# A graph-attention kernel on one core: the first layer's products in three half-precision parts, and who copies what

## The diff under test

**Half-precision parts.** ScalarE now writes the transposed tile as fp16 (`xp(t)[:, 0]`), and VectorE writes what is left, PSUM minus that, as a second fp16 (`low`); both lie where x lay. `rstd` carries a factor HSCALE and the weights a factor WSCALE; both are divided out later. W and Wa are split likewise (`weights_out`). A product of a tile is twelve fp16 matmuls of 512 columns (high x high, high x low, low x high, over four blocks) in place of four fp32 ones.

**Scores.** They are twelve small matmuls a tile with the tile as the stationary side, straight into a 128x512 bank for all tiles. The 16x512 copies and the 32 small transposes are gone; two transposes make the rows for `s_rows`.

**Order on VectorE.** In the opening, `low` of one tile and the statistics of a tile two batches ahead take turns. `coefficients` has five operations, not six. Of the mask work only casts 0 and 1 stay ahead of the product loop; casts 2 to 15 stand in it, two in each three tiles, and ScalarE does the stages. `value` is one instruction of 1024 columns. VectorE copies the first four transposed weight blocks of the fused weights after `value(29)`; ScalarE did it before.

```diff
-            for n in range(2 * MA + 3):
+            for n in range(3):
                 if n == 2:
                     sp.wait_ge(w_ps, 3)
                 load_half(sp, n)
-            sp.wait_ge(sT_ready, NT // SB)
-            sp.dma_start(s_rows.rearrange("b h i -> h b i"), ds_T[H:2 * H, :].rearrange("h (b i) -> h b i", b=NB)).then_inc(s_out, 16)
-            for n in range(2 * MA + 3, 2 * KB + 2):
+            sp.wait_ge(sT_ready, 1)
+            sp.dma_start(s_rows.rearrange("h b (t c) -> (h b t) c", c=P).rearrange("(a p) c -> p a c", a=2),
+                         s_T.rearrange("p (a c) -> p a c", a=2)).then_inc(s_out, 16)
+            for n in range(3, 2 * KB + 2):
...
+            def low(t):
+
+                dve.wait_ge(h0T_ready, t + 1)
+                nc.vector.tensor_tensor(xp(t)[:, 1, :], PS[:, B_T + t % 4, :], xp(t)[:, 0, :], ALU.subtract).then_inc(h0L_ready, 1)
+
+            def weights_out(k0, n):
+
+                dve.wait_ge(w_ps, n + 1)
+                bank = PS[:, B_M:B_M + 2, :]
+                nc.vector.tensor_scalar(WT[:, k0:k0 + 2, 0, :], bank, WSCALE, None, ALU.mult).then_inc(w_high, 1)
+                dve.wait_ge(w_high, n + 1)
+                nc.vector.scalar_tensor_tensor(out=WT[:, k0:k0 + 2, 1, :], in0=bank, scalar=WSCALE, in1=WT[:, k0:k0 + 2, 0, :],
+                                               op0=ALU.mult, op1=ALU.subtract).then_inc(w_copied, 1)
...
+            for b in range(1, NX):
+                for t in range(b * XQ, (b + 1) * XQ):
+                    low(t)
+                    if b + 2 < NX:
+                        tile_statistics(t + 2 * XQ)
+                if b + 2 < NX:
+                    variances0(b + 2)
+                    coefficients(b + 2)
...
+            nc.vector.tensor_scalar(d_s[:], PS[:, B_S, :].rearrange("p (t h) -> p t h", t=NT), 1.0 / (HSCALE * WSCALE), None,
+                                    ALU.mult).then_inc(ds_ready, 1)
             dve.wait_ge(ds_ready, 1)
+            nc.vector.tensor_copy(s_cols, s_v).then_inc(ds_ready, 1)
...
-                for s in range(2):
-                    last = nc.vector.tensor_tensor(val[:, t % 2].rearrange("p (h s d) -> p h s d", h=H, s=2)[:, :, s, :],
-                                                   PS[:, B_H + t % NH, :].rearrange("p (h d) -> p h d", h=H),
-                                                   bpm[:, t, :, s:s + 1].to_broadcast([P, H, D]), ALU.mult)
-                last.then_inc(val_ready, 1)
+                nc.vector.tensor_tensor(val[:, t % 2].rearrange("p (h s d) -> p h s d", h=H, s=2),
+                                        PS[:, B_H + t % NH, :].rearrange("p (h d) -> p h d", h=H).unsqueeze(2).to_broadcast([P, H, 2, D]),
+                                        bpm[:, t].unsqueeze(3).to_broadcast([P, H, 2, D]), ALU.mult).then_inc(val_ready, 1)
...
             for t in range(NT):
                 value(t)
-                if t < 2 * (KB - MA) - 4:
-                    stage(2 * MA + 4 + t)
-                    if 2 * MA + 6 + t < 2 * KB:
-                        cast(dve, 2 * MA + 6 + t)
+                if t == NT - 3:
+                    for n in range(FC):
+                        dve.wait_ge(fused_ps, n + 1)
+                        nc.vector.tensor_copy(WpT[:, n, :], PS[:, B_F + n % 4, :]).then_inc(fused_copied, 1)
+                if t % 3 < 2 and t // 3 + 1 < KB:
+                    cast(dve, 2 * (t // 3 + 1) + t % 3)
                 if t >= 1:
                     rest(t - 1)
...
             for t in range(NT):
                 high(t)
-            for n in range(FIRST_LATE):
+                if t % 3 < 2 and t // 3 < KB:
+                    n = 2 * (t // 3) + t % 3
+                    act.wait_ge(packed, n + 1)
+                    dst, src = packed_words(n)
+                    nc.scalar.activation(dst, src, ACT.Copy).then_inc(stage_ready, 1)
+            act.wait_ge(fused_copied, FC)
+            for n in range(FC, FIRST_LATE):
                 fused_out(act, n)
...
-            def scores(q):
-                pe.wait_ge(h0T_ready, SB * (q + 1))
-                if q >= 2:
-                    pe.wait_ge(sT_ready, q - 1)
-                rows = xts(q * SB, SB)
+            def scores(t):
+                pe.wait_ge(h0L_ready, t + 1)
                 for k in range(FC):
-                    last = nc.tensor.matmul(PS[0:2 * H, B_S + q % 2, :], Wa[:, k, :], rows[:, :, k * P:(k + 1) * P],
-                                            start=k == 0, stop=k == FC - 1)
-                last.then_inc(sT_ps, 1)
+                    for hp, wp in ((0, 0), (0, 1), (1, 0)):
+                        last = nc.tensor.matmul(PS[:, B_S, t * 2 * H:(t + 1) * 2 * H], xp(t)[:, hp, k * P:(k + 1) * P], Wa[:, k, wp, :],
+                                                start=t == 0 and k == 0 and hp == wp, stop=k == FC - 1 and hp == 1, skip_group_check=True)
+                if t == NT - 1:
+                    last.then_inc(sT_ps, 1)
...
             for t in range(NT):
                 product(t)
-                if t < 2:
-                    mask_tile(MA + t)
-                elif t % 2 == 0 and t // 2 + 1 < KB - MA:
-                    mask_tile(MA + t // 2 + 1)
+                if t % 3 == 2 and t // 3 < KB:
+                    mask_tile(t // 3)
```

More of the change, by code:

```diff
@@ L291, in build @@
         bpm = carve(NT, H, 2)
-        Wa = carve(FC, 2 * H)
+        Wa = carve(FC, 2, 2 * H, dt=FP16)
         a_col = carve(2, FC)
@@ L432, in link, with tile_statistics, variances0 @@
                 dve.wait_ge(norm_ready, step[0])
[L434 to L439 removed]
+            def tile_statistics(t):
+                if t % XQ == 0:
+                    dve.wait_ge(x_in[t // XQ], 16)
+                nc.vector.bn_stats(stats[:, t, :], xt(t)).then_inc(stats_done, 1)
+            def variances0(b):
                 for i in range(XQ):
@@ L525, in first_vector @@
             nc.vector.tensor_scalar(negd_j[:], d_v, -1.0, None, ALU.mult).then_inc(bias_set, 1)
-            stage(2 * MA)
-            cast(dve, 2 * MA + 2)
-            stage(2 * MA + 1)
-            cast(dve, 2 * MA + 3)
+            cast(dve, 1)
+            dve.wait_ge(ds_ps, 1)
+            nc.vector.tensor_copy(s_T, PS[:, B_ST, 0:2 * P]).then_inc(sT_ready, 1)
             chained = [0]
@@ L543, in first_vector @@
             chain(nc.vector.scalar_tensor_tensor(out=c_x, in0=t_i, scalar=SLOPE, in1=lk, op0=ALU.mult, op1=ALU.subtract))
-            stage(2 * MA + 2)
-            cast(dve, 2 * MA + 4)
             dve.wait_ge(exp_done, 2)
@@ L548, in first_vector @@
             chain(nc.vector.tensor_scalar(bm, bm, VSCALE * LSCALE, None, ALU.mult))
-            stage(2 * MA + 3)
-            cast(dve, 2 * MA + 5)
             def den_rest(s):
@@ L684, in product @@
                 for k in range(FC):
-                    last = nc.tensor.matmul(PS[:, B_H + t % NH, :], xt(t)[:, k * P:(k + 1) * P], WT[:, k, :],
-                                            start=k == 0, stop=k == FC - 1)
+                    for hp, wp in ((0, 0), (0, 1), (1, 0)):
+                        last = nc.tensor.matmul(PS[:, B_H + t % NH, :], xp(t)[:, hp, k * P:(k + 1) * P], WT[:, k, wp, :],
+                                                start=k == 0 and hp == wp, stop=k == FC - 1 and hp == 1)
                 last.then_inc(h_ps, 1)
@@ L714, in first_tensor @@
                     transposes(t + 2)
-                if t % SB == SB - 1:
-                    scores(t // SB)
-                if t >= NT - 4 * MA + 3 and t % 4 == 3:
-                    mask_tile((t - (NT - 4 * MA + 3)) // 4)
-            pe.wait_ge(sT_ready, NT // SB)
-            for t in range(NT):
-                last = nc.tensor.transpose(PS[:, B_DS, t * 2 * H:(t + 1) * 2 * H], ds_T[:, t * P:(t + 1) * P], identf[0:2 * H, 0:2 * H])
+                scores(t)
+            pe.wait_ge(ds_ready, 2)
+            for a in range(2):
+                last = nc.tensor.transpose(PS[:, B_ST, a * P:(a + 1) * P], s_flat[:, a * P:(a + 1) * P], identf[:])
             last.then_inc(ds_ps, 1)
```

88 lines of the change are left out of this document (39 added, 49 removed).

## What the kernel has to compute

```python
h = jnp.maximum(_layernorm(x, axis=-1), 0.0)
h = (h @ W.T).reshape(n, 8, 64)                    # first product
e_src = jnp.einsum('nhd,hd->nh', h, a_src)         # scores
e_dst = jnp.einsum('nhd,hd->nh', h, a_dst)
e = leaky_relu(e_src[:, None, :] + e_dst[None, :, :], 0.2)
alpha = softmax(where(adj + I > 0, e, -inf), axis=1)
x = x + jnp.einsum('ijh,jhd->ihd', alpha, h)
# second layer: mean over neighbours, three dense products, relu
```

## Where the time went without the edit

| | us |
|---|---|
| median of three executions (1787.53 to 1793.53) | 1787.6 |
| the profiled execution | 1791.72 |
| its span, first to last instruction | 1789.8 |
| PE busy | 1740.0 (97%) |
| DVE busy | 1509.6 (84%) |
| ACT busy | 1184.4 (66%) |
| first product starts / ends on PE | 73.8 / 197.3 |
| first matmul of the rounds | 239.09 |

### One profiled run, no edit

How to read it: one execution, slowest core, us unless ns; L and a number is a source line. 1 busy time by engine, 2 the same in 40 slices (tenths; PEclk the granted TensorE clock), 3 DMA queues, 4 the chain that set the end, 5 groups by cost and what they waited for, 6 DMA issues and landing times.

```text
span 1789.8 us, 48761 instructions
## 1 busy us (share of the span) xinstructions
PE 1740.0 (97%) x20864; PEld 1321.2 (74%) x20864; DVE 1509.6 (84%) x1888; ACT 1184.4 (66%) x1451; POOL 51.1 (3%) x83
## 2 busy tenths in 40 slices
PE   6999999999999999999999999999999999999998
PEld 3444479999999999999999999984444444444443
DVE  6797489999999999999999999976775866767764
ACT  5434489999989999899999999967776100011000
POOL 0023100000000000000000000000000000000000
PEclk9999999999999999999999999999999999999999
DMA  8598446555474555655552653316555443444420
GB/s 285 194 305 285 144 166 214 163 180 163 140 287 157 174 170 163 238 192 169 174 169 81 230 184 107 98 31 191 179 186 137 136 105 102 117 117 117 109 72 29
DMA packets 190898, 289.06 MB, mean 162 GB/s; under 512 B 80376, under 2 KB 113400, under 8 KB 181592
## 3 DMA queue, kind: packets, MB, share of 16 engines
q1 hardware_dynamic: 172728, 244.62, 43.7%
q0 software_dynamic: 9360, 34.87, 5.7%
q10 hardware_dynamic: 8720, 8.41, 1.4%
HBM read 219.50 MB, written 68.35 MB: 161 GB/s over the span
## 4 chain that ended last, share of the span: by engine, by line
PE 76%; DVE 18%; issue 4%; ACT 2%; DMA 0%; DVEq 0%; ACTq 0%; SPq 0%
PE PS L1014 39%; PE PS L1373 21%; PE PS L1311 6%; PE PS L685 5%; DVE arena L914 4%; DVE arena L920 4%; PE PS L669 2%; DVE arena L898 2%; DVE arena L194 2%; PE PS L262 2%; PE PS L205 1%; DVE region L1072 1%; DVE arena L1203 1%; DVE arena L927 1%; PE PS L1299 1%
## 5 line engine op out<-in xcount | busy, mean ns | idle before, releaser
L1014 PE MATMUL PS<-arena 128*128 128x130 f16 (+1 forms) x16384 | 942.6, 221 | 10.0 <-issue 5.2
L1014 PEld LDWEIGHTS PS<-arena 128*128 128x128 fp8e4 x16384 | 934.5, 98 | 11.3 <-issue 11.3
L840 ACT ACTIVATE arena<-arena,bias_j 128x1024 fp8e4<-128x1024 f32 x768 | 808.1, 1142 | 6.0 <-DVE arena L914 5.2
L914 DVE TENSOR_TENSOR arena<-arena,region 128x1024 int32<-128x1024 int32 x256 | 312.0, 1219 | 18.9 <-ACT arena L840 8.7
L920 DVE TENSOR_TENSOR arena<-arena,region 128x1024 int32<-128x1024 int32 x256 | 311.6, 1217 | 0.0
L1482 ACT ACTIVATE region<-PS 128x512 f32<-128x512 f32 x64 | 38.2, 597 | 350.0 <-PE PS L1373 348.7
L1373 PE MATMUL PS<-arena,fused 128*128 128x512 f16 x1024 | 225.2, 381 | 2.9 <-DVE fused L1427 2.9
L1373 PEld LDWEIGHTS PS<-arena,fused 128*128 128x128 fp8e4 x1024 | 100.5, 98 | 125.2 <-issue 5.5
L898 DVE TENSOR_SCALAR arena<-arena,negd_j 128x1024 uint8<-128x1024 f32 x256 | 191.2, 747 | 0.0
L1311 PE MATMUL PS<-fused,region 128*128 128x512 f16 x768 | 170.8, 379 | 0.3 <-ACT region L1240 0.3
L1373 PE MATMUL PS<-arena,region 128*128 128x512 f16 x768 | 168.5, 379 | 0.0
(11 more groups left out here) (150 smaller groups left out, 1156.2 us busy)
## 6 DMA issues: line engine op xcount, KB each, us to landing
arena<-vals_dram SPq DMA_DIRECT2D x256, 272.0 KB, 3.4
arena<-in_adj_dram SPq DMA_DIRECT2D x64, 1024.0 KB, 5.5
vals_dram<-arena POOLq DMA_DIRECT2D x32, 544.0 KB, 5.2
arena<-s_rows_dram SPq DMA_DIRECT2D x32, 512.0 KB, 4.8
maskT_dram<-region SPq DMA_DIRECT2D x8, 2048.0 KB, 11.4
region<-maskT_dram SPq DMA_DIRECT2D x16, 1024.0 KB, 9.7
region<-x_self_dram POOLq DMA_DIRECT2D x32, 512.0 KB, 5.1
attn_dram<-arena SPq DMA_DIRECT2D x32, 256.0 KB, 5.3
```

The costliest lines, as they stand in the source:

```text
L840: last = nc.scalar.activation(stp[:, n % SRING, j, :].bitcast(FP8), srow[:, r % 2, :], ACT.Relu, bias=bias_j[:, h, t:t + 1], scale=BIG, sa ...
L914: nc.vector.tensor_tensor(words(mp[:, n % RING]), words(stp[:, n % SRING]), mask_words(b, g), ALU.bitwise_and).then_inc(mp_ready, 1)
L1014: last = nc.tensor.matmul(PS[:, k, o:o + n], branch[:, g % RING, j, q // 2 * P:(q // 2 + 1) * P].bitcast(FP8), vt[:, t, v:v + n], start=fi ...
```

## On the chip

The kernel now needs 1.0% less time.

The change makes the kernel faster: 1772.9 us (median of four executions, 1770.7 to 1773.5) against 1788.5 (four, 1787.5 to 1793.5), a ratio of 0.990 with a 95% interval from 0.989 to 0.9915, so 1.0% less time. The forecast was 1768.6, 1.1% less. The profiled execution after took 1770.67 us, 21.1 less than the profiled one before.

What follows compares the result with a forecast made beforehand. TensorE bound the product loop before, VectorE would after: opening, first value, loop and transfers put the last product at 178.3 instead of 197.3, 19.0 us less. The profiled 1791.7 becomes 1772.7, by the median 1768.6 us; own range 1763 to 1774.

Steps and rivals of the forecast that it cites:

- Bound and its change: Product loop: TensorE sets the end from 118 us before; after, VectorE is the bound, TensorE alone done at 165.6.
- Opening: Before the first products: VectorE paces batches of four tiles, 6.07 becoming 6.75 us; low clock taken as 0, at most 4.
- Scores to the first value: From the scores' copy at 73.9 to value(0): 86.0 instead of 93.0; a late maximum could cost 4.3 us.
- Product loop: VectorE's value, rest and casts sum to 87.7 us up to the end of value(27); three tiles take 10.4 us.
- Transfers: Loads and stores in the product loop: late stores add 2.0 us, bounds 0 and 8.4.
- Fused weights: Behind the last product: VectorE's first copy lets the fifth step start 3.1 us later, against 3.2 before; no change.
- Sum: Last product ends at 178.3 instead of 197.3: 19.0 us less, 1768.6 us by the median.
- (1): Rival: transfers hold the product loop, costing 9 us in place of 2; 1775 to 1777 us, chance 0.18.
- (3): Rival: TensorE stays the bound of the product loop; products end at 166 to 170, 1757 to 1760 us, chance 0.06.
- (4): Rival: TensorE's clock falls to 1.2 GHz in the product loop, which ends at 257 instead of 197; 1847 us, chance 0.04.
- (2): Rival: a later start, from the maximum or the opening's clock, costs 4 us; 1773 us, chance 0.08.
- (5): Rival: the change is neutral, the slack being eaten elsewhere before the rounds; 1787 us, chance 0.02.

Runs made afterwards that it cites:

- e1: The changed kernel without the high x low part of the first product (8 matmuls a tile, not 12): ratio 0.990 to the kernel before.
- e2: The changed kernel with the low x low part added to the first product (16 matmuls a tile, not 12): ratio 0.998 to the kernel before.
- e3: The changed kernel with the 16 stage copies of mask words moved back from ScalarE to VectorE: ratio 0.995 to the kernel before.
- e6: The changed kernel storing only the values of heads 0 to 3, half the bytes of each store: ratio 0.989 to the kernel before.
- e4: The changed kernel with the four fused-weight copies moved back from VectorE to ScalarE, behind its last high part: ratio 0.9945 to the kernel before.
- e9: The changed kernel with seven of the product loop's mask casts moved from VectorE to ScalarE: ratio 0.990 to the kernel before.
- e11: e9 with stores of heads 0 to 3 only, half the stores' bytes: 1761.1 us, ratio 0.985 to the kernel before.
- e7: The changed kernel with three more 512-column matmuls a tile in the opening, into an unused PSUM bank: ratio 0.990 to the kernel before.
- e12: e9 with the loads of the second layer's first two weight blocks moved forward on SyncE's queue: 1769.6 us, ratio 0.990 to the kernel before.
- e5: The changed kernel with all four low parts of an opening batch ahead of its four statistics, not in turn: ratio 0.996 to the kernel before.
- e8: The changed kernel with casts 0 and 1 moved among the last low parts, loads 3 and 4 issued earlier: ratio 0.989 to the kernel before.
- e10: e9 with casts 0 and 1 also moved ahead among the last low parts: ratio 0.991 to the kernel before.

## Review

### Why the prediction was right, and where it was off

- **Bound and its change (right).** I read TensorE as the bound before and VectorE as the bound after. e1, e2 and e3 show it: a third less of TensorE's work changed the time by nothing that can be measured, a third more cost 18 us, and 9.6 us more of VectorE's cost 9 to 10.
- **Opening (right, 6.75 against 6.76).** The sum of rows held to 0.01, and `low` cost 0.6, not its whole 0.69. One batch took 7.5, when ScalarE's short work on a transfer stood between two copies. The clock fell to 0.63 as feared and cost nothing; the price that the prediction gave to it in the last eight tiles, 1.7 us a tile, was too high, 1.25 measured. In three places the prediction's own terms add to 0.2 less than it wrote (23.0, 71.7 and 85.8 for 23.2, 71.9 and 86.0); with them the forecast of value(0) would have been nearer.
- **Scores to the first value (86.0 against 85.5).** The maximum was in time: its user (L555) ran at 77.74 without a wait, so the 4.3 held back for it was not needed. The 0.5 lies ahead of that line: the small operations between `d_s` and cast 1 took 1.4 where I had 1.8.
- **Product loop (10.4 against 10.18).** The term that was mis-sized is `value`: I left it at 1.21 and it is 1.14, 28 times 0.07, 2.0 us before `value(27)`.
- **Transfers (2.0 against 1.5).** VectorE waited for ScalarE's high parts, which wait for stores, 1.5 us in all, in four times; one low part took 1.64 us in place of 1.22 besides. ScalarE idle behind stores was one of the signs by which I would have been wrong; it came, 39.4 us in 22 times, and meant nothing for the end, as e6 shows. The sign was badly chosen: VectorE's wait behind ScalarE is the one that counts. value(27) ended at 173.2 where I had 175.7: 0.5 from the start, 2.0 from `value`. The last five products then run back to back behind value(23), so the last one ends at TensorE's own pace, 3.0 behind value(27), at 176.2.
- **Fused weights (the step that failed).** "No change" was right in size, 3.2 before and 3.2 after, and wrong in its reason: I had the first copy decide, and in the profile after the landing of the weights does, by 0.6 us. I had listed that load's 3 MB only as something that delays stores. And as a part of the change the copies on VectorE are worth 8 us (e4), not nothing.
- **Sum.** The profile gives 21.1 less where I had 19.0; medians give 15.5 and the ratio 17.4. The time forecast by the median is 4.3 below the measured one, in the range. That the profile came out 2.1 better than the forecast and the median 4.3 worse is the spread of single executions: the profiled one lay 3.3 above the median of four before and 2.2 below it after. The part behind the rounds' start was equal, 1550.7 and 1550.65, though the first 64 matmuls of the rounds took 5.47 in place of 3.84 at a clock of 0.77 to 0.50.
- **Rivals.** Transfers (1) are not the bound of the loop in this kernel (e6), but they are the next one (e9 against e11). That TensorE stays the bound (3) fell with e1. The clock in the product loop (4) read 1.00 from 100 us on, with TensorE waiting once in each group. The psum cycling of the Trainium skill (TensorE: Matmul & The Clock Gate, "A second HAM failure mode: psum-queue depth-cycling") did not show in this loop, at 44.2 busy of 50. With two parts, where TensorE waits before nearly every product, the clock read 0.83 to 0.91 for a while (e1), and a product took up to 2.4 in place of 1.90. (2) fell with value(0); (5) with the time.

### What to carry to other kernels

Follow one clock time, the end of the stage, and sum the engine that will be the bound after the change, not the one that was: of the 27 us that TensorE's arithmetic promised 21 arrived. Taking work off one engine more pays only until the next bound, which may be bytes: the same seven casts were worth 2 us with the traffic full and 9 with half the stores. And look at everything that the first instruction behind the stage waits for, the late loads too: a gap of 2 us or more there cost its own length and then the clock.

### What the runs showed of the hardware

- TensorE's idle time ahead of the fifth step, always behind sixteen transposes of 1.9 us, and what the step then took (3.7 at full clock): idle 0.5 to 1.4, 3.67 to 3.70 (the change, e3, e6, e7, e12); idle 2.2, 5.4 (e1, e5); idle 3.2 to 3.4, 5.3, 6.4 and 6.6 (e8, e9, e10); idle 8.2, 5.15 (e4). A wait of 2.2 to 3.4 us there cost 1.6 to 3.0 more.
- The first 64 matmuls of the rounds stand behind an idle time of 2.0 us in every kernel. They took 3.84 in the kernel before, e2 and e9 to e12, and 5.47 in the others; what decides between the two was not found.
- Queued behind whole stores, the 1 MB load of the fifth step's weights took 22.7 to 31.2 us to land, against 14.6 before and 18 to 20 with half the stores. Loads and stores together moved 328 (e3) to 402 GB/s (e12) at a DMA share of 0.99 to 1.03, so the share alone does not tell how many bytes more would fit.
- One instruction of 1024 columns out of PSUM costs 1.14 to its follower, two of 512 cost 1.21.
